# One wait of GpSimd moved from the second layer's gates to the first layer's

## The diff under test

GpSimd waits for hg_done 2 and no longer for hg_done 4 before it makes b2_lo. Nothing else is different: the order of GpSimd's instructions and all other waits stay.

```diff
             pool.wait_ge(b2_hi_done, 1)
-            pool.wait_ge(hg_done, 4)
+            pool.wait_ge(hg_done, 2)
             nc.gpsimd.tensor_tensor(b2_lo[:, :], b2_f[:, :], b2_hi[:, :].bitcast(F32),
                                     ALU.subtract).then_inc(b2_lo_done, 1)
             pool.wait_ge(bias_in, 16)
             pool.wait_ge(left_added, 2)
             nc.gpsimd.tensor_tensor(sums[:, 0:HALF_T, RIGHT:], ...
```

## What the kernel has to compute

```python
def reference(x, itok, W, Wr, A, B, W_base, b_base, W_router, lora_A, lora_B):
    # first layer: x is 8 x 128 tokens of 512; 8 experts of rank 16, two are chosen for each token
    logits = x @ Wr.T + 5.0 * one_hot(itok)
    gates = top2_softmax(logits)
    c = x @ W.T + 2.0 * einsum('bter,bte,eor->bto', einsum('btd,erd->bter', x, A), gates, B)
    # second layer: the same form on c
    w = top2_softmax(c @ W_router.T)
    h = einsum('td,erd->ter', c, lora_A)
    return x + (c @ W_base.T + b_base + 2.0 * einsum('ter,eor,te->to', h, lora_B, w))
```

## Where the time went without the edit

| what | value |
|---|---|
| device time, median of 3 | 71.44 us |
| profiled execution: its own time, its span | 72.19 us, 70.4 us |
| TensorE busy, granted clock | 67.0 us (95%), full speed in all 40 slices |
| VectorE, ScalarE, GpSimd busy | 58.8, 29.7, 22.2 us |
| chain that ended last | TensorE 95% |
| GpSimd idle before L284 | 31.4 us, ended by VectorE L575 |
| VectorE L583 (128x512, reads PSUM) at 51.30, GpSimd idle | 0.68 us |
| VectorE L583 twice, from 60.22, while GpSimd does L288 and L294 | 1.29 us for the two |

### One profiled run, no edit

The page is one execution under the profiler, slowest core; times in us unless marked ns, Lnnn a source line. Parts: engine busy times, 40 slices in busy tenths (PEclk is TensorE's granted clock), DMA queues, the critical chain, the costliest instruction groups (busy, mean ns, idle before and its releaser), DMA issues.

```text
span 70.4 us, 1147 instructions
## 1 busy us (share of the span) xinstructions
PE 67.0 (95%) x414; PEld 65.9 (94%) x414; DVE 58.8 (84%) x135; ACT 29.7 (42%) x54; POOL 22.2 (32%) x21
## 2 busy tenths in 40 slices
PE   5999999999999999999999999999999999999950
PEld 5999999999999999999999999999999999988940
DVE  1076799999699999999999997998999988789760
ACT  0640346557991448998998320074200101400000
POOL 4000000299999997000000000000000004999800
PEclk9999999999999999999999999999999999999999
DMA  0899999996000000000000000000000000009974
GB/s 0 219 337 390 390 398 399 414 344 257 12 0 0 0 0 0 0 9 0 5 0 0 0 0 0 0 0 0 0 0 9 0 0 0 0 5 370 373 275 175
DMA packets 3989, 7.71 MB, mean 110 GB/s; under 512 B 528, under 2 KB 1808, under 8 KB 3984
## 3 DMA queue, kind: packets, MB, share of 16 engines
q1 hardware_dynamic: 3696, 7.31, 27.5%
q10 hardware_dynamic: 288, 0.33, 1.4%
HBM read 5.54 MB, written 2.10 MB: 109 GB/s over the span
## 4 chain that ended last, share of the span: by engine, by line
PE 95%; DVE 1%; issue 0%
PE ps L782 43%; PE ps L718 27%; PE ps L813 18%; PE ps L695 4%; PE ps L806 2%; PE ps L698 1%; DVE x_f L689 1%
## 5 line engine op out<-in xcount | busy, mean ns | idle before, releaser
L284 POOL TENSOR_TENSOR b_lo<-b_f,b_hi 128x512 fp32r<-128x512 f32 x1 | 1.3, 1281 | 31.4 <-DVE turn_f L575 31.4
L782 PE MATMUL ps<-t_hi,wm_hi 128*128 128x392 f32 x24 | 8.3, 345 | 0.0
L782 PE MATMUL ps<-t_lo,wm_hi 128*128 128x392 f32 x24 | 8.2, 341 | 0.0
L782 PE MATMUL ps<-t_hi,wm_lo 128*128 128x392 f32 x24 | 8.2, 341 | 0.0
L718 PE MATMUL ps<-wm_hi 128*128 128x256 f32 (+1 forms) x32 | 6.9, 342 | 0.0
L274 POOL TENSOR_TENSOR wm_f<-x_f 128x512 f32<-128x512 f32 x2 | 2.6, 1321 | 12.0 <-DMA x_f<-xt 12.0
L718 PE MATMUL ps<-wm_lo,wm_hi 128*128 128x256 f32 (+1 forms) x32 | 6.3, 321 | 0.0
L718 PE MATMUL ps<-wm_hi,wm_lo 128*128 128x256 f32 (+1 forms) x32 | 6.2, 318 | 0.0
L718 PEld LDWEIGHTS ps<-wm_hi 128*128 128x128 f32 x32 | 5.9, 217 | 0.0
L676 DVE TENSOR_TENSOR x_f<-ps,x_f 128x512 f32<-128x512 f32 x7 | 4.7, 690 | 1.0 <-PE ps L813 0.9
L718 PEld LDWEIGHTS ps<-wm_hi,wm_lo 128*128 128x128 f32 x32 | 5.5, 197 | 0.0
(11 more groups left out here) (112 smaller groups left out, 186.9 us busy)
## 6 DMA issues: line engine op xcount, KB each, us to landing
x_f<-xt SPq DMA_DIRECT2D x4, 512.0 KB, 9.0
out<-x_f SPq DMA_DIRECT2D x7, 256.0 KB, 2.0
wm_f<-wm SPq DMA_DIRECT2D x3, 580.0 KB, 6.8
c_f<-ar SPq DMA_DIRECT2D x1, 272.0 KB, 8.8
wm_f<-s SPq DMA_DIRECT2D x2, 128.0 KB, 3.2
turn_f<-s_late SPq DMA_DIRECT2D x1, 256.0 KB, 7.9
bias_all<-bias SPq DMA_DIRECT2D x1, 256.0 KB, 9.6
b_f<-b SPq DMA_DIRECT2D x1, 256.0 KB, 9.2
```

What stands on the lines that cost most here:

```text
L284: nc.gpsimd.tensor_tensor(b2_lo[:, :], b2_f[:, :], b2_hi[:, :].bitcast(F32), ALU.subtract).then_inc(b2_lo_done, 1)
L782: mm = nc.tensor.matmul(ps[:, bank, 0:SIDE], left(low_x, t, c), right(low_r, c), start=(clears and c == 0 and n == 0), stop=(c == 1 and n ...
```

## Measured

Change in run time: +1.3%.

The change made the kernel slower: 72.42 us in the median (four runs, 72.33 to 72.65) against 71.5 us before (71.36 to 71.66). The ratio is 1.0133, with a 95% interval of 1.0098 to 1.0168, so 0.95 us with an interval of 0.70 to 1.20 us. The prediction had 72.1 us and a range up to 72.35. Every ratio here leaves out the slow runs, those over 1.5% above the fastest of their kernel, while a median holds all runs, so the two can stand 0.2 us apart.

What follows compares the result with a forecast made beforehand. TensorE was taken to bound the kernel where the change acts, so gain 0; a 1.0 us routing hold costs it 0.7 us: 71.44 + 0.7 = 72.14 us, predicted as 72.1 us, range 71.5 to 72.35.

Steps and rivals of the forecast that it cites:

- No gain from an earlier b2_lo: In the stage TensorE bounds, b2_lo already ended at 60.39 before its first reader at 60.91, so the gain is 0.
- b2_lo itself is free at its new place: At 49.8 to 51.1 us VectorE only runs operations reading PSUM, which keep their 0.65 to 0.68 us beside GpSimd.
- The two engines exclude each other for a whole operation: In the second routing, bias add L288 (1.24 us) should hold VectorE's small operations, which read SBUF twice, by about 1.0 us.
- two long operations at 23 us: GpSimd's L277 took 2.06 us instead of about 1.3, VectorE's L475 1.95 instead of 0.98, in the kernel before.
- The rival: In the second routing, 64-element operations slip past GpSimd or 0.35 us slack absorbs their loss: 71.44 us; within 0.3%, chance 0.18.
- The hold and the slack: Before the turns, gated values end at 59.96 instead of 58.96; TensorE needs the second half at about 59.35.
- The loss term: TensorE starts the turns' second half at about 60.05 instead of 59.35, losing 0.7 us, with nothing won back behind.

## Review

### Why the prediction was right in its mechanism and too low in its number

**The main cause.** What got slower is VectorE's second routing (its choice of experts for layer two), and through it TensorE, which lost 0.67 us. The one changed wait releases b2_lo early, and with it the bias add that stands behind b2_lo in GpSimd's program. That add reads SBUF for 1.23 us just as VectorE begins the small operations that choose the experts, which read two SBUF operands. The first of them took 1.22 us instead of 0.22; the gated values were 0.99 us late; TensorE had 0.32 us to spare before it turns their second half, so it lost 0.67 us. With the bias add alone put back behind the second layer's gates the small operation took 0.22 us again, TensorE lost nothing and the time was that of before within the noise (ratio 1.0019, 0.9981 to 1.0058).

**No gain from an earlier b2_lo: right.** The prediction said that TensorE bounds this stage and that b2_lo, the low part of the second matrix, was ready before its reader anyway. In the kernel with only b2_lo early the stretch from the first product with bm to the last add was 18.55 us, as before.

**b2_lo itself is free at its new place: right.** The prediction said that VectorE only runs operations there that read PSUM. Beside it VectorE only ran operations that take at least one operand from PSUM, and they kept their 0.40 to 0.56 us.

**The two engines exclude each other for a whole operation: right, also for very small ones.** The prediction took this from two long operations at 23 us of the trace of before and forecast that the bias add holds the routing up. The rival was that operations of 64 elements would slip past. They don't: with the add halved the first of them took 0.69 us, beside a GpSimd operation of 0.70 us. With b2_lo and the bias add back to back in the routing two VectorE operations in turn took 1.28 and 1.15 us. What differs when nobody is held is the reading: with a GpSimd fill of 0.74 us, which reads nothing, in place of the early add the first small operation took 0.23 us.
The Trainium skill, "SBUF — State Buffer", section "Who interferes with whom", says that a VectorE instruction with two SBUF inputs contends with a GpSimd instruction that reads SBUF and not with one that only writes it, and that one with at most one SBUF input does not contend outside the 2-port modes. All three parts agree with these traces: 1.22 us beside the add, 0.23 us beside the fill, 0.40 us for an operation with one input in PSUM beside b2_lo.
The Trainium skill, "SBUF — State Buffer", section "Summary: rules for kernel authors", says that of such a pair the second one to issue is blocked until the first finishes. The traces agree: the held operations ended 0.07 to 0.08 us behind GpSimd's, whether that was 0.70 or 1.23 us long.

**The hold and the slack: sized right.** Forecast were a hold of 1.0 us, and gated values that end at 59.96 for a TensorE that needs them at 59.35, which with 0.1 us of signalling makes 0.7 us of loss. The traces show 0.99 and 0.67 us. That sum leaves about 0.3 us of slack, while the prediction's rival speaks of 0.35; measured were 0.32. With holds of 0.47, 0.99 and 1.97 us the difference of hold and loss was always 0.32 us, so the loss is the hold less this slack, and nothing behind gives any back.

**The number: the step that failed is the last one, the loss added to the time before and the range drawn around the sum.** 71.44 + 0.7 gave 72.14, and the upper bound allowed 0.91 us in all; measured were 72.42 us, 0.92 us over the median beside it. The loss term holds: the stage shows 0.67 us, and 0.66 in a second trace. The time before was taken as 71.44 us from three runs, and it was 0.06 us low beside the first comparison and 0.22 low over all: the kernel before took 71.66 us in the median of its 46 runs, from 71.26 to 72.68. With that the sum is 72.33 us. The changed kernel took 72.49 us in the median of its 16 runs, from 71.92 to 73.20. Single runs of one kernel thus differ by more than the whole loss, and the range left 0.2 us for that. The page of before had a sign of it: its profiled execution took 72.19 us, 0.75 over the median, at full clock.

The loss as it was first measured is too large for the stage: its interval (0.70 to 1.20 us) just misses 0.67. Timed again in more rounds, the same kernel was 0.60 us over before (0.33 to 0.85). Where the other 0.25 us of the first comparison came from stays open. The changed wait cannot act before 49 us, since GpSimd's program is the same up to it, and up to the first product with bm (the layer-one matrix) neither trace of the changed kernel is longer than that of before. What the traces do show is that executions differ there by themselves: that product started between 48.52 us and 49.25, latest in the kernel before. All of the difference arises ahead of TensorE's first product with the tokens: the load of its weights starts between 22.20 and 22.93 us (22.93 in the kernel before), and from there to the first product with bm it is 26.32 us in each of the seven traces. So in the traces the executions differ by up to 0.73 us in a part that the changed wait cannot reach, and otherwise only by what the edits do behind 49 us. Whether chance of this kind made the first comparison larger is not shown, since its timed runs have no traces.

### What to carry to other kernels

A wait that is loosened on an engine that works in program order releases everything behind it up to the next wait that binds: cost all of it, at the moment at which it will now run. Beside a chain of VectorE operations that TensorE waits for, keep GpSimd operations that read SBUF away from those with two SBUF inputs. In this kernel they were free where one of VectorE's operands came from PSUM, and a fill, which reads nothing, was free beside two operations with two SBUF inputs. The price of a collision goes by the length of GpSimd's operation, not by that of VectorE's: here it was that length less about 0.25 us (0.47 us for 0.70, 0.99 for 1.23, 1.97 for two of 2.51 together). Only the slack in front of the bounding engine comes off it.

### What the runs showed that was not expected

The two engines take turns. With b2_lo and the bias add back to back in the routing VectorE got exactly one small operation in between (it ended at 56.46 us, the next one at 57.64), and was held twice, 1.97 us in all for 2.51 us of GpSimd work. GpSimd's operations were not visibly longer for it (1.29 and 1.22 us); the one that went in between needs only about 0.2 us. At 23 us of the changed kernel's trace the operations are long and the turns can be seen on both sides. A VectorE operation had begun 0.06 us ahead, and GpSimd's took 2.08 us for 1.29; the next one of VectorE took 1.96 for 0.98; the next one of GpSimd took 2.04 for 1.29. So who comes first decides who pays, and a small operation that arrives 0.1 us late can take more than five times its own length (1.22 us for 0.22).
